# Dense operands for the long kernels, earlier tails and tile loads, shares turned before their store, and residual loads in pieces

## The edit

- Real and imaginary parts are kept side by side in one tile, and the batch is the innermost axis of the inputs (also in the host layout). A complex product is two products and one sum of twice the size, the second with the parts of one operand in reversed order; the powers are kept with their negatives for that. The second half of the scaled inputs is worked out ahead of the third chunk.
- Row scatters go ahead of address scatters. The tails wait only for the table of region ends, no longer for the whole tile table and the row scatters; the first four tile loads wait for tails and row scatters, and only the address loads for the address scatters.
- TensorE turns the shares, so that their store has 48 runs of 1 KB instead of runs of 8 bytes.
- The residual sums are loaded in 48 pieces of 128 KB, one behind every second result scatter from the ninth on, and GpSimd's loop is written out for all 112 tiles.

```diff
-            CB = [take(NB * P, "p (c h) -> p c h", c=NB) for _ in range(2)]
-            VV = [[take(HC * LB, "p (h b) -> p h b", h=HC) for _ in range(2)] for _ in range(2)]
-            CC = [[take(HC * NB * LA, "p (h c a) -> p h c a", h=HC, c=NB) for _ in range(2)] for _ in range(2)]
+            CB = take(2 * P * NB, "p (r h c) -> p r h c", r=2, h=P)
+            VV = [take(2 * HC * LB, "p (r h b) -> p r h b", r=2, h=HC) for _ in range(2)]
+            CC = [take(2 * HC * LA * NB, "p (r h a c) -> p r h a c", r=2, h=HC, a=LA) for _ in range(2)]
...
-            def cmul(step, re, im, ur, ui, fr, fi, tmp, neg=False):
-                step.add(V.tensor_tensor(tmp[0], ur, fr, ALU.mult))
-                step.add(V.tensor_tensor(tmp[1], ui, fi, ALU.mult))
-                step.add(V.tensor_tensor(tmp[2], ur, fi, ALU.mult))
-                step(V.tensor_tensor(tmp[3], ui, fr, ALU.mult))
-                step.add(V.tensor_tensor(re, tmp[0], tmp[1], ALU.subtract))
-                if neg:
-                    step(V.scalar_tensor_tensor(im, tmp[2], -1.0, tmp[3], ALU.mult, ALU.subtract))
-                else:
-                    step(V.tensor_tensor(im, tmp[2], tmp[3], ALU.add))
+            def cmul(step, res, u, fr, fi, shape):
+                n = math.prod(shape)
+                one, two = (t[:, 0:n].rearrange("p (r h w) -> p r h w", r=2, h=shape[1]) for t in TM)
+                step.add(V.tensor_tensor(one, u, fr, ALU.mult))
+                step(V.tensor_tensor(two, u[:, ::-1, :, :], fi, ALU.mult))
+                step(V.tensor_tensor(res, one, two, ALU.add))
...
             for k in range(7):
...
+                pre.add(V.scalar_tensor_tensor(minus(k + 1), a, -2.0, c, ALU.mult, ALU.mult))
+                pre(V.scalar_tensor_tensor(plus(k + 1), a, 2.0, c, ALU.mult, ALU.mult))
...
-                    cmul(ck, cr[:, :, :, a], ci[:, :, :, a], br, bi, fr, fi, tmp, neg=True)
+                    cmul(ck, cc[:, :, :, a, :], CB[:, :, hp, :], fr, fi, sh[1:])
...  SyncE
-            sp.wait_ge(post_dve, POST_STEPS)
-            sp.wait_ge(x_scat, 16 * SLOTS * NB)
+            sp.wait_ge(post_dve, 3)
             zero_tails(sp, 0)
             sp.wait_ge(pw_exp, 2)
             sp.wait_ge(tails, 16 * NE)
-            sp.wait_ge(home_scat, 16 * SLOTS * NB)
+            sp.wait_ge(x_scat, 16 * SLOTS * NB)
...
+            at_first = [(None, n) for n in range(TG)]
+            rows_of = [tile_row(t) for t in at_first]
+            for t, r in zip(at_first, rows_of):
+                load_x(t, r)
+            sp.wait_ge(home_scat, 16 * SLOTS * NB)
+            for t, r in zip(at_first, rows_of):
+                load_home(t, r)
+            in_eights(tile, NTILE, sp, TG)
...  GpSimd
-            for c in range(CHUNKS):
-                pool.dma_start(kept[:, c * CHUNK:c * CHUNK + CHUNK, :], ...).then_inc(h_in, 16)
...
-            in_eights(store, NTILE, pool)
+            for t in range(NTILE):
+                store(t)
+                if t % 2 == 0 and t // 2 - TG in range(NB * TT):
+                    keep(t // 2 - TG)
...  ScalarE
-            act.wait_ge(post_dve, POST_STEPS)
-            act.wait_ge(x_scat, 16 * SLOTS * NB)
+            act.wait_ge(post_dve, 3)
             zero_tails(act, 1)
...
-            act.dma_start(share_d.rearrange("(c p) k -> p c k", p=P), pw[:]).then_inc(share_out, 16)
+            S.copy(share_T.rearrange("c (p k) -> c k p", k=TOPK), bank[7] ...).then_inc(share_turned, 1)
+            act.wait_ge(share_turned, 1)
+            act.dma_start(share_d.rearrange("(c p) k -> c (p k)", p=P), share_T).then_inc(share_out, 16)
...  VectorE, ahead of writing the next scatter addresses
+                    if b:
+                        dve.wait_ge(home_scat, 16 * SLOTS * b)
...  TensorE
+            pe.wait_ge(post_dve, POST_STEPS + 3)
+            for n in range(TOPK):
+                ins = PE.transpose(bank[7][0:NB * TT, n * P:(n + 1) * P], pw[:, :, n], ident[:])
+            ins.then_inc(share_full, 1)
```

## The program it belongs to

```python
# 1. long kernels: a state-space convolution kernel per image token row
dtA = A * dt[:, None];  dA = (1 + dtA / 2) / (1 - dtA / 2)          # complex, (256, 64)
V = exp(log(dA)[:, :, None] * arange(256))                          # powers of dA
K = 2.0 * einsum('chn,hnl->chl', C * B[None], V).real               # (16, 256, 256)
h = concat([K, take(W, x_txt, axis=1) + b], axis=1)                 # (16, 384, 256)
# 2. attention, 16 heads of 16
h = h + attention(layernorm(h), w_qkv, w_out, b_out)
# 3. experts: the top 2 of 16 with softmaxed shares, and a shared expert
n = layernorm(h)
scores, idx = top_k(n @ router_w.T + router_bias, 2);  shares = softmax(scores)
out = h + sum_k shares[k] * expert[idx[k]](n) + shared_expert(n)    # 6144 tokens
```

## The kernel as it stood

| what | value |
|---|---|
| median of three runs | 1609.7 us (1605.8 to 1614.1) |
| profiled execution: its own time, its span | 1607.3 us, 1605.4 us |
| busy: TensorE, VectorE, ScalarE, GpSimd | 1137.3, 1075.9, 651.6, 443.2 us |
| first load of a long kernel from kern_d issued at | 185.57 us |
| VectorE's third chunk of long kernels: shifted products from, to | 121.70, 139.3 us |
| issue of the 12 residual loads from, for | 1274.32, 6.34 us (544 ns each) |
| issue of the tails by SyncE from, for | 1282.33, 4.18 us |
| first tile's transposition on TensorE, idle before it | 1311.93, 43.03 us |
| two trips of the expert loop (four tiles each) start at | 1512.67, 1520.88 us |
| one scatter of results on GpSimd | 971 ns |

### One profiled run, no edit

One profiled execution on the slowest core, in us unless ns is written; L12 is line 12 of the kernel. 1 busy time (PEld: TensorE's weight loads), 2 busy tenths in 40 slices (PEclk: granted clock), 3 DMA queues, 4 the chain that ended last, 5 costly groups with the idle time before them and its releaser, 6 DMA issues. The chain is left out here.

```text
span 1605.4 us, 24589 instructions
## 1 busy us (share of the span) xinstructions
PE 1137.3 (71%) x7074; PEld 648.4 (40%) x7075; DVE 1075.9 (67%) x3048; ACT 651.6 (41%) x1551; POOL 443.2 (28%) x423
## 2 busy tenths in 40 slices
PE   0222367889889888889889898899947327888840
PEld 0222332344444444444444444444424226666630
DVE  8999467777877877777877877777713204444448
ACT  0010122655555554555555555555534013333320
POOL 0000131113423323233233233133102404444430
PEclk9966676999999999999999999999978659999985
DMA  5010143324335344245265245344182384444459
GB/s 209 13 41 27 52 112 85 93 62 90 65 103 92 62 103 81 61 99 93 68 84 104 71 85 76 87 77 67 50 177 30 78 192 122 124 128 125 128 172 378
DMA packets 129275, 159.20 MB, mean 99 GB/s; under 512 B 54534, under 2 KB 105830, under 8 KB 127590
## 3 DMA queue, kind: packets, MB, share of 16 engines
q1 hardware_dynamic: 91702, 98.07, 22.9%
q0 software_dynamic: 15552, 35.72, 12.5%
q10 hardware_dynamic: 21920, 24.17, 5.7%
HBM read 92.13 MB, written 67.62 MB: 100 GB/s over the span
## 5 line engine op out<-in xcount | busy, mean ns | idle before, releaser
L1126 DVE TENSOR_REDUCE mx<-bank 128x1 f32<-128x384 f32 x768 | 408.8, 553 | 198.5 <-PE bank L1350 189.5
L764 ACT ACTIVATE EX<-bank 128x384 f32<-128x384 f32 x768 | 370.4, 492 | 400.4 <-PE bank L1363 378.8
L1350 PE MATMUL bank<-KO,QO 96*128 96x384 bf16 x768 | 264.2, 347 | 44.5 <-DVE mx L1126 34.3
L1363 PE MATMUL bank<-QO,KO 99*128 99x384 bf16 x768 | 257.5, 337 | 37.0 <-ACT EX L764 34.5
L1374 PE MATMUL bank<-EX,VP 128*32 128x384 f32 x1536 | 172.7, 523 | 0.8 <-ACT EX L764 0.8
L633 POOL DMA_INDIRECT home_d<-homes,pos x96 | 93.4, 972 | 273.6 <-DVE pos L1082 249.2
L677 POOL DMA_INDIRECT y_d<-moe_arena,xm x112 | 108.7, 971 | 162.8 <-DVE moe_arena L1202 109.2
L1434 PE MATMUL bank<-moe_arena 128*128 x448 | 120.0, 391 | 40.4 <-issue 38.8
L1192 DVE SCALAR_TENSOR_TENSOR moe_arena<-moe_arena,bank 128x128 f32<-128x128 f32 x112 | 32.2, 288 | 173.5 <-ACT moe_arena L821 173.5
L1350 PEld LDWEIGHTS bank<-KO,QO 96*128 96x128 bf16 x768 | 76.5, 100 | 171.4 <-DVE mx L1126 87.5
L613 POOL TENSOR_TENSOR R<-RC 128x768 f32<-128x768 f32 x32 | 47.0, 1468 | 339.9 <-DVE RC L992 339.9
(11 more groups left out here) (181 smaller groups left out, 1907.2 us busy)
## 6 DMA issues: line engine op xcount, KB each, us to landing
qk_d<-TQ SPq DMA_DIRECT2D x64, 288.0 KB, 2.8
moe_arena<-x_d SPq DMA_DIRECT2D x112, 128.0 KB
QO<-qk_d SPq DMA_DIRECT2D x64, 192.0 KB
KO<-qk_d SPq DMA_DIRECT2D x64, 192.0 KB
moe_arena<-y_d SPq DMA_DIRECT2D x12, 1024.0 KB, 7.5
QO<-qk_d SPq DMA_DIRECT2D x64, 96.0 KB
KO<-qk_d SPq DMA_DIRECT2D x64, 96.0 KB
h_d<-h ACTq DMA_DIRECT2D x16, 384.0 KB
```

What stands on the lines that cost most here:

```text
L764: S.activation(EX[:, i % EXN, :], PB[(UNITS * n + i) % 2][:, 0:T], ACT.Exp).then_inc(exp_done, 1)
L1126: V.tensor_reduce(mx[:, t, h:h + 1], PA[(UNITS * b + i) % 3][:, 0:T], AX.X, ALU.max, negate=True)\
L1350: PE.matmul(PA[w % 3][:, 0:T], QO[b % 2][0:OPS, h, t * P:(t + 1) * P], KO[b % 2][0:OPS, h, :], start=True, stop=True).then_inc(a_full, 1)
L1363: PE.matmul(PB[w % 2][:, 0:T], KO[b % 2][0:OPS + 3, h, t * P:(t + 1) * P], QO[b % 2][0:OPS + 3, h, :], start=True, stop=True).then_inc(b_f ...
```

## A guess before measuring

It saw three stages with different bounds: VectorE in the long kernels, TensorE waiting for its first tile at the handover, and TensorE's 8.2 us per four tiles in the loop. Sum: 1609.7 - 33 - 32 = 1545 us, range 1533 to 1562.

## Timing with the edit

The kernel now needs 3.8% less time.

The changed kernel took 1550.4 us (median of four runs, 1547.5 to 1557.5), beside 1611.9 us for the kernel before: a ratio of 0.9618, 95% interval 0.9585 to 0.9652. The forecast was 1545 us in 1533 to 1562. The profiled execution took 1547.5 us with a span of 1545.6 us, 59.8 us less than the span before. Both profiled executions were among the faster ones of their kernels (1607.3 us beside a median of 1611.9, 1547.5 beside 1550.4). Four marks cut both spans into the same five stages: the first load of a long kernel, the last residual store, the first tile's transposition on TensorE, and the last result scatter.

What follows compares the result with a forecast made beforehand.

Steps and rivals of the forecast that it cites:

- the powers: Long-kernel stage: larger instructions cut the powers from 16.7 us a chunk to about 15.
- the shifted products: Long-kernel stage: three products, 17.6 us a chunk with strided access, become nine dense instructions of 1.2 us, some 10.5 us.
- the first tile load: Handover: 7.8 us before; afterwards row loads and a short transfer put the first tile near 1280 instead of 1312.
- Long kernels: VectorE hardly waits; a chunk falls from about 34 to 25 us, and 33 us reach the end.
- the extra negated powers: Long-kernel stage: they take some 3 us off the 36 us that four chunks give.
- The dense price: VectorE: a dense add takes 0.69 us for 512 elements, 1.23 us for 1024; about 0.15 us is fixed per instruction.
- Handover: Between attention and experts, where TensorE idles 43 us for its first tile: 32 us gained.
- the landing of the tails: Handover: tails start near 1266 and land by about 1275, with 2.1 MB and the scatters alone at about 400 GB/s.
- What the forecast named as causes: Handover: tails issued after the last scatter, behind 6 MB of residual loads; first tile load beside a 25 us share store.
- Attention: Stage up to the last residual store: forecast difference 0 us.
- Loop and mixing: Expert loop stays at 8.2 us per four tiles, GpSimd's scatters and pieces below that, nothing lost; mixing at the end unchanged.
- the forecast's way to a slower end: Expert loop: 48 pieces each delay it by half a scatter's 3.1 us landing, adding 74 us, about 1619 us.

## Afterwards

### Why the prediction came out right, and where its steps missed

**The main cause.** The kernel became 61 us faster for three reasons. VectorE built the long kernels 29 us sooner, mostly because the shifted products (the scaled inputs times the powers 64, 128 and 192) now read and write densely. The first expert tile reached TensorE 25 us sooner after the last residual store (22.5 us instead of 47.5): the tails had landed 16.6 us after that store instead of 39.1 us, and the first tile load took 4.4 us instead of 7.8 us, as the residual loads, the store of the shares in 8-byte runs and the late tails were out of their way (put back, they cost 6.4, 9.2 and 5.6 us). And the attention ran 7 us shorter; 4.7 us of these lie between the first and the last residual store, where swapping the row scatters with the address scatters was shown to matter. With the long-kernel part alone the kernel took 1585.7 us beside 1611.5 us, and its own stage ended at 155.9 us instead of 185.6 us; with only the scatter order put back the changed kernel took 1561.9 us instead of 1550.4 us.

**Long kernels: mechanism right, size too large.** The forecast priced nine dense instructions of 1.2 us for the shifted products, 10.5 us a chunk, and 10.9 us was measured (17.4 us before). It gave the powers a gain of 1.7 us a chunk, and 1.0 us was measured, because it had read them as 16.7 us before, where the rows give 16.0 us; it took a whole chunk for about 34 us, and the fourth took 33.5 us. So 7.5 us a chunk came instead of about 9. Of the 30 us in four chunks the extra negated powers took 2 us back (3 us were forecast), and the inputs landed 0.8 us earlier: 29 us in all instead of 33. The dense price itself was right: 692, 1225 and 2292 ns for 512, 1024 and 2048 elements. The Trainium skill, page "VectorE: DVE Perf Modes", section "The TRN2 errata — SBUF-src ops pay a fixed extra latency per instruction", gives (N+151)/0.96 ns for an fp32 add of two tensors, which is 691 and 2291 ns at 512 and 2048; the trace agrees.

In the kernel before, instructions that read one operand with 512 bytes from element to element took 1.01 us per 512 elements, and those that write at a step of 16 bytes 1.06 us. The Trainium skill, page "SBUF — State Buffer", section "Door 1: The DMA port swizzle", says that an access which crosses to a new 16-byte line pays a penalty; the trace agrees with 1.01 us beside 0.69 us dense.

**Handover (last residual store to first tile): 25 us instead of 32.** The step that failed is the landing of the tails. The forecast let them start 2 us after the last residual store and land by 11 us, at 400 GB/s beside the scatters. They started after 2.1 us, but their issue took 5.7 us and they landed only after 16.6 us; the transfers moved 250 to 300 GB/s at first and then ever less. The forecast took the transfers beside the tails for harmless. Beside the address scatters, the end of the residual store and the store of the shares, the tails took 14.5 us from the first issue to the last landing, and beside the row scatters, with the old order alone put back, 18.6 us. With the old order and tails that wait for all scatters, so that no scatter ran beside them, they took 7.8 us at about 340 GB/s. So the scatters are the likely cause, but they were not taken away alone, and how they slow the tails was not tested. The rest held: the first tile load took 4.4 us.

What the forecast named as causes (residual loads, late tails, the store of the shares) were all real, and none of them is the whole. Put back into the changed kernel, each costs a part of the 25 us: the residual loads ahead of the loop 6.4 us, late tails with the old scatter order 5.6 us (the order alone 1.7 us), and the shares in 8-byte runs 9.2 us. These add up to 21.2 us. The parts need not add up, as the other direction shows: in the kernel before, the scatter order alone shortened the handover by 14.0 us, and there the tails then went out ahead of the residual loads. The new wait of the first tile loads (for tails and row scatters, no longer for the address scatters) was not put back by itself.

**Attention: 7 us that the forecast did not have.** It took the attention for untouched and did not price the order of the scatters there, although that order holds in every batch. With rows first, almost all full periods (from one residual store to the next) took 61.1 to 61.7 us; with addresses first some took 62 to 67 us, and in these kernels ScalarE and VectorE stood now and then, for up to 4.6 us, on a wait that the profile cannot put to an engine of this core. That the order makes the periods uneven is shown by swapping it alone, both ways: put back in the changed kernel, it cost 11.5 us of time, 9.7 us of them in the attention; put into the kernel before, it took 3.5 us off the attention.

Not all of the 7 us is shown to come from it. 2.6 us lie ahead of the first residual store, and that stretch took 183.7 to 187.0 us in the four kernels with rows first and 183.7 to 187.4 us in the four with addresses first. With only the residual loads put back, rows first, the attention took 1078.3 us, nearly the 1078.8 us of the kernel before. And what exactly stood is open. One stall of the kernel before fell between 623.8 and 627.1 us, while its last row scatters, the operand loads of the next batch and long-kernel loads were under way together; rows-first scatters are issued 7.6 us earlier and miss that burst. This reading is argued, not tested.

**Loop and mixing: as forecast.** Trips stay at 8.2 us per four tiles, and the loop took 241.1 us instead of 239.2 us. GpSimd had room for the 48 pieces of residual sums; a delay of 1.5 us each, the forecast's way to a slower end, did not come.

So the time lay inside the range, 5 us above the point given, but partly by luck, because errors cancelled: 65 us were forecast from two stages, 54 us came from those two, and 7 us from a third.

### What to carry to other kernels

Before a long transfer is moved out of a gap, list everything in that gap that shares the transfer engines: here scatters, tails, shares and residual loads did, and putting back what concerned one or two of them cost 2 to 9 us. A store in 8-byte runs is dear for its packets and not for its bytes: 48 KB held up another queue's load by some 10 us, and a transposition on TensorE, which was idle then, removed it. And when the order of two groups of transfers is swapped inside a loop, price it in every iteration, not only where it was swapped for, and ask which transfers run beside the group that now comes last.

### What was not expected of the hardware

- With the shares stored in 8-byte runs again, the transfer engines were almost fully busy at 1 to 5 GB/s for about 8 us while 6144 such runs went out, and a 128 KB load from another issuing engine took 14.08 us instead of 4.37 us. The Trainium skill, page "DMA: Bandwidth & Descriptors", section "Issuing engines are not separate DMA queues", says that transfers of all issuing engines run on the same 16 and interleave; the trace agrees, with these 14.08 us.
- The same scatters, in bytes, held the transfer engines for less time in the other order: GpSimd's queue took 12.5% of 16 engines' span in the kernel before and 7.1% with only the order of the scatters swapped, at the same 35.72 MB. Over all eight profiles it was 12.5 to 13.3% with addresses first and 7.1 to 7.6% with rows first.
- The 16 tails of 128 KB, from one zeroed tile, took 7.8 us and moved at about 340 GB/s when no scatter was under way, and took 14.5 us beside address scatters and 18.6 us beside row scatters. The residual loads of the kernel before moved at about 400 GB/s.
